# A recommender's pair products on one core: GpSimd rests between parts of its gathers, and a last chunk with four hot groups

**Profile.** One profiled execution on the slowest core, in us unless ns is written; L12 is line 12 of the kernel. 1 busy time (PEld: TensorE's weight loads), 2 busy tenths in 40 slices (PEclk: granted clock), 3 DMA queues, 4 the chain that ended last, 5 costly groups with the idle time before them and its releaser, 6 DMA issues.

```text
span 656.9 us, 11435 instructions
## 1 busy us (share of the span) xinstructions
PE 637.6 (97%) x4928; PEld 198.8 (30%) x4928; DVE 535.7 (82%) x513; ACT 241.4 (37%) x181; POOL 402.4 (61%) x423
## 2 busy tenths in 40 slices
PE   3799999999999999999999999999999999999998
PEld 1233323333233333333323323232223232222243
DVE  6999999999789896969679989877888777889900
ACT  3657696777345455555124355000000000000002
POOL 5777776765766667576657757766766667560000
DMA  8923303022123021102220202002211202001000
GB/s 289 353 82 88 95 13 93 13 77 80 47 57 92 13 57 49 43 14 63 59 61 13 61 11 62 14 12 60 62 32 43 60 13 62 11 14 49 1 0 1
DMA packets 26963, 38.08 MB, mean 58 GB/s; under 512 B 9552, under 2 KB 16352, under 8 KB 26784
## 3 DMA queue, kind: packets, MB, share of 16 engines
q1 hardware_dynamic: 13568, 30.49, 14.1%
q0 software_dynamic: 13312, 6.84, 6.4%
q10 hardware_dynamic: 32, 0.01, 0.0%
HBM read 22.36 MB, written 0.01 MB: 34 GB/s over the span
## 4 chain that ended last, share of the span: by engine, by line
PE 95%; DVE 2%; DMA 1%; ACT 1%; issue 0%; SPq 0%; DVEq 0%
PE tps L705 34%; PE zps L727 29%; PE mlp_ps L778 16%; PE mlp_ps L758 11%; PE tps L778 4%; DVE prods L683 2%; DMA ids<-in_hot_ids 1%; PE zps L714 0%; ACT eT L555 0%; ACT eT L548 0%; PE mlp_ps L783 0%; DVE hot L626 0%; DVE parts L618 0%; DVEq L305 0%; DVE zs L618 0%
## 5 line engine op out<-in xcount | busy, mean ns | idle before, releaser
L683 DVE TENSOR_TENSOR prods<-tps,eT 128x1024 f32<-128x1024 f32 x400 | 468.1, 1216 | 83.3 <-PE tps L705 82.2
L490 POOL DMA_INDIRECT rows<-in_table,idx x416 | 401.7, 966 | 187.1 <-issue 113.2
L705 PE MATMUL tps<-eT,weights 32*128 32x512 f32 x1600 | 241.2, 640 | 2.2 <-ACT eT L555 2.2
L727 PE MATMUL zps<-prods,select 128*32 128x512 f32 x1600 | 203.8, 602 | 1.2 <-DVE prods L683 0.3
L705 PEld LDWEIGHTS tps<-eT,weights 32*128 32x128 f32 x1600 | 71.6, 182 | 133.7 <-DVE prods L683 74.5
L758 PE MATMUL mlp_ps<-hot,parts 128*32 128x512 bf16 x1344 | 90.8, 385 | 13.1 <-DVE hot L626 9.7
L537 ACT ACTIVATE hot<-ids,minus_code 128x2048 bf16<-128x2048 int16 x47 | 93.8, 1995 | 26.0 <-PE mlp_ps L758 25.8
L540 ACT ACTIVATE hot<-hot,ones 128x2048 bf16<-128x2048 bf16 x47 | 94.1, 2002 | 1.5
L778 PE MATMUL mlp_ps<-zs,w1s 128*128 128x512 f32 x182 | 87.2, 611 | 0.0
L727 PEld LDWEIGHTS zps<-prods,select 128*32 128x32 f32 x1600 | 36.3, 108 | 148.8 <-DVE prods L683 90.0
L506 ACT ACTIVATE zs<-zps 128x512 f32<-128x512 f32 x28 | 16.7, 597 | 152.9 <-PE zps L727 152.9
(11 more groups left out here) (29 smaller groups left out, 49.2 us busy)
## 6 DMA issues: line engine op xcount, KB each, us to landing
eT<-eT SPq DMA_DIRECT2D x38, 192.0 KB
ids<-in_hot_ids SPq DMA_DIRECT2D x14, 512.0 KB
rows<-in_table,idx POOLq DMA_INDIRECT x416
eT<-eT SPq DMA_DIRECT2D x38, 128.0 KB
eT<-eT SPq DMA_DIRECT2D x38, 64.0 KB
zs<-in_hot_table SPq DMA_DIRECT2D x4, 512.0 KB, 7.5
w1s<-in_w SPq DMA_DIRECT2D x1, 1792.0 KB
weights<-in_wt SPq DMA_DIRECT2D x1, 960.0 KB, 9.3
```

Of the source, the lines that this page charges most:

```text
L490: pool.indirect_dma_start(rows[:, k % ROW_SLOTS, m * EMB:(m + 1) * EMB], None, table, bass.IndirectOffsetOnAxis(ap=idx[:, g, t, m:m + 1], ...
L683: dve.tensor_tensor(prods[:, at % PROD_SLOTS, 2 * half:2 * half + 2, :], tps[:, (2 * at + half) % PAIR_BANKS, :, :], tiles, ALU.mult).then ...
L705: last = pe.matmul(tps[:, (2 * at + half) % PAIR_BANKS, bank, :], weights[part, n, :], eT[part, slot_of(t, g), :], start=True, stop=True)
L727: last = pe.matmul(zps[EMB * r:EMB * (r + 1), :], select[:, off:off + EMB], prods[:, at % PROD_SLOTS, bank, :], start=kt < KT - 1 and slot ...
```

**Starting point.**

- median of 3 runs: 660.6 us (659.91 to 661.2)
- the profiled execution: 658.74 us, its span 656.9 us
- TensorE matmul busy: 637.6 us, 97%
- VectorE busy: 535.7 us, 82%
- ScalarE busy: 241.4 us, 37%
- GpSimd busy: 402.4 us, 61%; 401.7 us of it in 416 gathers
- GpSimd idle before gathers: 187.1 us: 113.2 us issue, 66.9 us behind VectorE's products
- a fill of 16x128 f32 on GpSimd (`place`): 195 ns
- granted TensorE clock: 1.00 in every stretch read

**Task.**

```python
e = jnp.stack([tbl_0[ids[:, 0]], ..., tbl_39[ids[:, 39]]], axis=1)      # 2048 x 40 x 32
vi = e[:, _I_IDX, :]                                                     # 780 pairs (i < j)
vj = e[:, _J_IDX, :]
z = jnp.einsum('bke,kef,bkf->bk', vi, W, vj)                             # 2048 x 780
h = jnp.concatenate([z, dense_ctx], axis=1)                              # 2048 x 796
h = jnp.maximum(h @ W_top1 + b_top1, 0.0)                                # 512
h = jnp.maximum(h @ W_top2 + b_top2, 0.0)                                # 256
y = h @ W_top3
```

**Change tried.** All four chunks now have four hot groups, where the last had two; so 24 groups are gathered instead of 26. Chunk 1's MLP steps, which stand in chunk 2, are cut into the longer batches that chunk 0's have, and the look-ups of the four groups follow the batches of the first layer. GpSimd, from the fourth gathered group on, waits behind each part for the landing of all its gathers, and then writes a tile of its own, `idle`, three times, each time after the fill before it is done.

```diff
-HOT_COUNT = (4, 4, 4, 2)
+HOT_COUNT = (4, 4, 4, 4)
...
-        starts = list(range(0, len(tile) - 1, 2)) if t > 1 else [0, 4] if at < 2 else [0]
+        starts = list(range(0, len(tile) - 1, 2)) if t == CHUNKS - 1 else [0, 4] if at < 2 else [0]
...
-            if batch[-1][2] == 0 and batch[-1][3] < len(hots) and batch[-1][4] == KT - 1:
+            if hots and batch[-1][2] == 0 and batch[-1][4] == KT - 1:
...
+RESTS_FROM = 3
+RESTS = 3
...
+        idle = sb("idle", [1, 200])
...
+        rested = sem("rested")
...
+            def rest(k, m):
+
+                pool.wait_ge(rows_gathered[k % ROW_SLOTS], k // ROW_SLOTS * (16 * GATHERS) + 16 * (m + 1))
+                number = (k - RESTS_FROM) * len(PARTS_AT) + sum(a <= m for a in PARTS_AT) - 1
+                for again in range(RESTS):
+                    wait(pool, rested, number * RESTS + again)
+                    pool.memset(idle[:, :], 0.0).then_inc(rested, 1)
...
                     pool.indirect_dma_start(
                         rows[:, k % ROW_SLOTS, m * EMB:(m + 1) * EMB], None, table,
                         bass.IndirectOffsetOnAxis(ap=idx[:, g, t, m:m + 1], axis=0),
                     ).then_inc(rows_gathered[k % ROW_SLOTS], 16)
+                    if k >= RESTS_FROM and (m + 1 in PARTS_AT or m + 1 == GATHERS):
+                        rest(k, m)
```

**After the run.** Run time went up by 9.7%.

The changed kernel takes 724.2 us (719.1 to 729.8, 10 runs) against 660.1 us (658.95 to 661.2, 10 runs) before: 1.0975 times, 95% interval 1.0938 to 1.1011, 64 us slower. Its profiled execution took 725.41 us, its span 723.6 us; the one of before had 656.9 us.

A forecast was written before the change was run, and what follows sets the result against it. The prediction took TensorE to bound the kernel before, with GpSimd's rests delaying the last transpose 50 us and overlapping 11 us of look-ups. It summed 660.6 + 48 to about 708 us and predicted 706 us, range 674 to 738.

The forecast's parts named there:

- more look-ups cost their length: Chunk 2 on TensorE: 16 more look-up units cost about 11 us, from chunk 1's 159.6 us against chunk 2's 148.4 us.
- The rests lengthen GpSimd's group beyond what TensorE leaves it: GpSimd, 21 resting groups: 2.5 us a part, 27.5 us a group; the last transpose comes near 647 us, 50 us later.
- The two prices overlap and do not add: TensorE needs 11 us of the 50 us delay for look-ups anyway, so look-ups and rests overlap, leaving 39 us starving.
- 39 us of starving: TensorE's share of the 50 us later last transpose that its 11 us of added look-ups do not fill.
- the gathers' own time: On GpSimd, gathers start every 1.25 us (0.94 us and 0.30 us before it), so a group takes 20.0 us without rests.
- The sum: Whole kernel: 660.6 + 48, about 708 us, from the last transpose about 50 us later; the stated prediction is 706 us.
- the case of 2.1 us a rest: Shorter rests on GpSimd, 2.1 us a part instead of 2.5 us, would give 685 us for the kernel.
- The way to a faster kernel: VectorE's products, freed from gathers in flight, regain some 10 us over 400: about 659 us; faster by over 0.2%: 0.07.

**Why the prediction came out right, and where it was off.**

The forecast was 706 us, in a range of 674 to 738 us; measured are 724.2 us. The main cause of the 64 us is that the rests make GpSimd the engine that sets the time. With them a group of gathers takes it 28.0 us (18 groups between the transposes at 156.13 and 660.24 us), while TensorE, in the kernel with the four hot groups and no rests, takes 26.5 us for each of the six groups of its second and third chunk and 24.0 us in the fourth (159.3, 158.9 and 144.0 us a chunk). The last transpose of gathered rows moved from 597.0 to 660.2 us.

- **TensorE is bound by its own work before, so more look-ups cost their length.** Said: 11 us, from the chunk before it that already had four groups' look-ups (159.6 against 148.4 us). With the four hot groups and no rests the kernel took 669.2 us, 10 us more than before. Right.
- **The rests lengthen GpSimd's group beyond what TensorE leaves it.** Said: 2.5 us a rest (1.3 for the landing, 1.2 for the fills with the steps between them), 27.5 us a group. Measured over all 63 rests: 1.64 us for the landing and 0.91 us for the fills with their steps, 2.55 us together; a group takes 28.0 us. The mechanism was right. That the rest came out so close is in part luck: its two parts were off by 0.3 us each, in opposite directions.
- **The two prices overlap and do not add.** Right, and the strongest step. With the rests and only two hot groups in the last chunk, so 16 look-up units fewer on TensorE, the kernel took 769.7 us (one run), because GpSimd then has two more groups to gather. With additive prices it would have been 713 us.
- **39 us of starving.** The transposes wait 40.0 us, but this match is luck. The 39 us were what a delay of 50 us leaves beside 11 us of look-ups. The delay became 63.2 us; it holds, beside 40.0 us of waits and some 10 us of look-ups, some 13 us more. These are most likely matmuls at the lower clock: TensorE's are busy for 674.6 us against 647.5 us in the kernel that does the same ones without rests. No run isolates this share.
- **The mis-sized term is the gathers' own time.** The sum took 20.0 us for 16 gathers of 1.25 us, from the quiet rows at the end. The page before already had a mean of 966 ns instead of the 940 ns of those rows; with rests it is 975 ns, and with 0.30 us ahead of each the 16 take 20.4 us. So a group is 0.5 us longer than the forecast's 27.5 us, 10.7 us over 21 groups. In the profiled execution the first resting group also began 2.3 us late, at 72.9 us; that is no effect of the change, as in another execution of the same kernel it began at 70.6 us, with groups of 28.1 us. The last transpose thus came at 660 us and not at 647.
- **The clock behind the last stall was left out.** From the last transpose to the end it is 63.4 us now and 59.9 us before, 3.5 us more, and the granted clock is 0.50 in the 10 us behind it.
- **The sum has a slip of 2 us.** It puts the last transpose 50 us later and then adds 48, with no reason given; the case of 2.1 us a rest would likewise be 683 us and not 685. 10.7 + 2.3 + 3.5 + 2 = 18.5 us, and that is what lies between these 48 us and the 66.7 us by which the span of the profiled executions grew; the medians are 64 us apart.
- **The way to a faster kernel** was that gathers in flight hold VectorE's products up and the rests give that time back. The 400 products were busy for 468.1 us before and for 467.9 us with rests: nothing was won back.

That it is a threshold, and neither waiting nor filling by itself, is shown by doing one without the other. Fills alone: 670.3 us, 1 us above the kernel without rests, with all 50.9 us of them on GpSimd. Waits for landings alone: 678.1 us, 9 us above. Both: 724 us, 55 us above. In the kernel without rests GpSimd is held back by its plan, waiting for VectorE's progress, for 114.8 us; that is the slack in which the fills vanished. The slack counts group by group, not as one sum: with waits alone 42.3 us of it was left over, and still two groups came late, by 5.3 us, in the first two chunks.

The low clock is a result of the waits and hardly a cause of the time. With constant matmuls in TensorE's waits its clock rose from 0.964 to some 0.994, and the kernel went from 722.4 to 719.7 us, which is about the 2.2 to 3.5 us by which the stretch behind the last wait had grown. The Trainium skill ("TensorE: Matmul & The Clock Gate", "Why this matters for your kernels") says that idle gaps between bursts of matmuls take the clock back to its lower level; by that rule the trace agrees, with 0.50 granted behind the wait that ends at 661 us. But a lower clock costs nothing while the engine would only reach its next wait sooner. Where no wait follows, time is lost: behind the last one here, and, with waits for landings alone, 4.4 us behind the two late groups, where the granted clock is 0.70 and 0.83. That the clock is the cause of these 4.4 us is not shown by a run of its own.

On the landing, the Trainium skill ("DMA: Bandwidth & Descriptors", "Anatomy of one DMA — SWDGE (gpsimd) path") puts the fixed part of a DMA that GpSimd issues at about 2.0 us, most of it the confirmation that the last byte has landed. The trace agrees roughly: 0.94 us of the instruction and 1.44 us behind it, 2.4 us from the start of a gather of 128 rows until the wait for it ends; no row splits off the confirmation.

What stays open: why some landings take 3.3 us. No run takes the other transfers away.

**What to carry to other kernels.**

For an engine that is off the critical path, add up its busy time, its issue steps and its waits for one unit of work, and hold that against the time that the bound engine takes for the same unit. Below it, additions were nearly free here (50.9 us of fills cost 1 us); beyond it, each counts for every unit that follows until the engine has slack again, and a share of 59% busy says nothing of it. Do this for each stretch, as the bound engine's time for a unit changes (here 21.8 us a group in the first chunk, 26.5 us in the second and third, 24.0 us in the fourth). When two changes load two different engines, take the longer of the two chains, not the sum, and ask whether one change shortens the other's chain.

**What was not expected of the hardware.**

A landing was taken from the end of the last data movement, 1.3 us behind the last gather. The wait for it ended 1.4 us behind in the quiet case and after 1.64 us on average, with 3.3 us as the longest; an average has to be planned with, since every rest pays it.

The three fills of 1x200 f32 took 0.88 us together, 0.255 us each in the median; that leaves some 0.06 us for each semaphore step between them.

A mean granted clock of 0.964 is, by its two levels, half clock for some 7% of the run (an estimate). Taking nearly all of it away changed the time by 2.7 us, while another engine was the chain.
